# A third context buffer for a two-layer cross-attention kernel, and keys projected from two-part operands

**Profiler page.** One profiled execution on the slowest core, in us unless ns is written; L12 is line 12 of the kernel. 1 busy time (PEld: TensorE's weight loads), 2 busy tenths in 40 slices (PEclk: granted clock), 3 DMA queues, 4 the chain that ended last, 5 costly groups with the idle time before them and its releaser, 6 DMA issues.

```text
span 846.3 us, 22303 instructions
## 1 busy us (share of the span) xinstructions
PE 768.5 (91%) x7992; PEld 598.0 (71%) x7992; DVE 579.5 (68%) x1773; ACT 472.5 (56%) x1012; POOL 213.7 (25%) x212
## 2 busy tenths in 40 slices
PE   4879999999999888889997699999999998888996
PEld 2547777777767665579985477777777676577995
DVE  4867777777777776865545778788888678564332
ACT  2455666566655566346663366566666565644553
POOL 2553222123232314700006452332321111000000
PEclk9999999999999999999999799999999999899999
DMA  8898887868777913723326998698789796000001
GB/s 194 168 231 208 170 167 160 163 150 175 168 165 153 210 29 111 204 88 120 120 78 134 184 185 177 156 194 187 156 198 188 156 199 140 2 1 1 19 20 39
DMA packets 153754, 117.85 MB, mean 139 GB/s; under 512 B 81564, under 2 KB 145160, under 8 KB 153640
## 3 DMA queue, kind: packets, MB, share of 16 engines
q1 hardware_dynamic: 146400, 107.93, 58.4%
q0 software_dynamic: 4096, 6.57, 3.2%
q10 hardware_dynamic: 3152, 1.96, 1.0%
HBM read 76.17 MB, written 38.30 MB: 135 GB/s over the span
## 4 chain that ended last, share of the span: by engine, by line
PE 61%; DVE 10%; SPq 9%; DMA 8%; ACT 5%; issue 5%; ACTq 1%; POOL 1%; DVEq 0%; POOLq 0%
PE ps L1961 20%; PE ps L2105 7%; PE ps L2079 6%; PE ps L2128 6%; PE ps L2138 5%; DMA scr_q<-qp 4%; PE ps L2162 3%; SPq L477 3%; PE ps L2124 3%; DVE mx L1578 2%; ACT prob L1016 2%; SPq L460 2%; DMA QS<-scr_q 2%; DVE ps L1574 1%; PE ps L2399 1%
## 5 line engine op out<-in xcount | busy, mean ns | idle before, releaser
L1016 ACT ACTIVATE prob<-ps 128x400 f32<-128x400 f32 (+1 forms) x384 | 182.5, 500 | 90.0 <-PE ps L2128 83.9
L2105 PE MATMUL ps<-KS,QS 96*100 96x361 bf16 x512 | 164.9, 338 | 16.9 <-DMA QS<-scr_q 5.0
L1574 DVE CUSTOM_DVE_ANT_0 ps<-ps,biasq 100x361 f32<-100x361 f32 x256 | 135.4, 543 | 50.1 <-PE ps L2105 46.4
L1578 DVE TENSOR_REDUCE mx<-ps 100x1 f32<-100x361 f32 x256 | 126.8, 528 | 41.3 <-PE ps L2105 40.5
L2128 PEld LDWEIGHTS ps<-QS,KS 98*128 98x128 bf16 x1536 | 108.9, 100 | 50.5 <-issue 9.0
L2128 PE MATMUL ps<-QS,KS 98*128 98x100 bf16 x1536 | 133.6, 210 | 7.0 <-ACT prob L1016 4.6
L2079 PE MATMUL ps<-cT,wk 128*128 128x361 f32 x256 | 96.7, 488 | 7.8 <-PEq L2370 6.8
L2105 PEld LDWEIGHTS ps<-KS,QS 96*100 96x100 bf16 x512 | 63.5, 126 | 52.2 <-DVE mx L1578 15.8
L726 POOL TENSOR_TENSOR kp<-kr,kp 128x722 bf16<-128x722 f32 x32 | 48.7, 1521 | 179.7 <-ACT kp L987 179.4
L2138 PE MATMUL ps<-prob,V 128*17 128x100 f32 (+1 forms) x3072 | 79.6, 251 | 0.2 <-ACT xT L907 0.2
L2138 PEld LDWEIGHTS ps<-prob,V 128*17 128x17 f32 (+1 forms) x3072 | 64.4, 98 | 12.7 <-issue 9.3
(11 more groups left out here) (225 smaller groups left out, 1600.3 us busy)
## 6 DMA issues: line engine op xcount, KB each, us to landing
scr_k<-kp SPq DMA_DIRECT2D x93, 180.5 KB, 4.8
KS<-scr_k SPq DMA_DIRECT2D x62, 270.8 KB, 3.7
cT<-in_ctxT SPq DMA_DIRECT2D x32, 361.0 KB, 4.7
KS<-scr_k SPq DMA_DIRECT2D x62, 180.5 KB, 4.1
QS<-scr_q SPq DMA_DIRECT2D x60, 150.0 KB, 4.4
KS<-scr_k SPq DMA_DIRECT2D x62, 90.2 KB, 4.3
scr_q<-qp SPq DMA_DIRECT2D x42, 100.0 KB, 4.8
xg<-scr_x SPq DMA_DIRECT2D x32, 128.0 KB
```

Of the source, the lines that this page charges most:

```text
L1016: nc.scalar.activation(prob[0:KROWS[t], t, hg, :], ps[0:KROWS[t], c % 2, 0:HQ * S], ACT.Exp).then_inc(a["exp"], 1)
L1574: nc.vector.tensor_tensor_reduce(ps[0:S, banks[h % len(banks)], 0:S2], ps[0:S, banks[h % len(banks)], 0:S2], biasq[p][:, :], 1.0, -3.0e38, ...
L1578: nc.vector.reduce_max(mx[:, h:h + 1], ps[0:S, banks[h % len(banks)], 0:S2], axis=AX.X).then_inc(a["max"], 1)
L2105: mm(ps[0:S, banks[h % len(banks)], 0:S2], QS[p][0:SROWS, h, :], KS[p][0:SROWS, h * S2:(h + 1) * S2], start=True, stop=True).then_inc(a["s ...
```

**Starting point.**

- time, median of 3 runs: 854.06 us (851.41 to 854.3)
- the profiled execution: 848.49 us, its span 846.3 us
- PE busy: 768.5 us (91%)
- PE weight load busy (overlaps PE): 598.0 us (71%)
- VectorE (DVE) busy: 579.5 us (68%)
- ScalarE (ACT) busy: 472.5 us (56%)
- GpSimd (POOL) busy: 213.7 us (25%)
- chain that ended last, by engine: PE 61%, DVE 10%, SyncE's queue (SPq) 9%, DMA 8%, ACT 5%, issue 5%
- key projections (line 2079), all: 256 instructions, 96.7 us busy

**Reference program.**

```python
def attention(x, ctx, mask):          # 16 heads of 16; layer 1 has no mask
    q, k, v = split(x @ Wq + bq), split(ctx @ Wk + bk), split(ctx @ Wv + bv)
    scores = einsum('bhqd,bhkd->bhqk', q, k) / sqrt(16)
    attn = softmax(where(mask, -1e15, scores))
    return merge(einsum('bhqk,bhkd->bhqd', attn, v)) @ Wo + bo

x = x + tanh(g_xattn[0]) * attention0(layernorm(x), ctx, mask)
x = x + tanh(g_ffn[0])   * ffn0(layernorm(x))    # shared expert + top 2 of 8 experts, 256 -> 192 -> 256
x = x + tanh(g_xattn[1]) * attention1(layernorm(x), ctx)
x = x + tanh(g_ffn[1])   * ffn1(layernorm(x))    # 256 -> 1024 -> 256 with a low-rank expert term
```

**Modification.** There are three context buffers, taken in turn (n mod 3) instead of two; to make room, the two layers share one place for each attention weight. The load of context b+4 is issued in step b, after the same event as that of b+3 was before (the values of b+1 are projected). ScalarE and VectorE split context b+4 in step b (before: b+2). The keys of contexts 4 to 15 are projected from the high and low parts with the three products of `split_mm`, over 362 columns instead of 361; the keys of contexts 0 to 3 as before. The key weights are split too, once in each layer. Ahead of the steps, context 2 is loaded without a wait, and context 3 ahead of the loads of keys and queries of sequence 1 and of the query store that follows.

```diff
 SBANKS0 = (2, 3, 0, 1)
+NCTX = 3
+NRAW = 4
 K2_AT = ((3, 5), (7, 8))
...
         overlay("context_place",
-                [(f"cT{p}", [P, KT, NKT * P], F32) for p in range(2)] + [(f"wv{l}", [P, KT, D], F32) for l in range(2)],
-                [(f"cTl{p}", [P, KT, NKT * P], F32R) for p in range(2)] + [(f"wvl{l}", [P, KT, D], F32R) for l in range(2)])
-        cT, cTl = ([T[f"{n}{p}"] for p in range(2)] for n in ("cT", "cTl"))
-        cTh = [asb(f"cTh{p}", [P, KT, NKT * P], F32R) for p in range(2)]
-        wvh = asb("wvh", [P, KT, D], F32R)
-        wvl = [T[f"wvl{l}"] for l in range(2)]
-        for l in range(2):
-            w_attn[l]["v"] = T[f"wv{l}"]
+                [(f"cT{p}", [P, KT, NKT * P], F32) for p in range(NCTX)] + [("wv", [P, KT, D], F32)],
+                [(f"cTl{p}", [P, KT, NKT * P], F32R) for p in range(NCTX)] + [("wvl", [P, KT, D], F32R)])
+        cT, cTl = ([T[f"{n}{p}"] for p in range(NCTX)] for n in ("cT", "cTl"))
+        cTh = [asb(f"cTh{p}", [P, KT, NKT * P], F32R) for p in range(NCTX)]
+        wvh, wkh, wkl = (asb(n, [P, KT, D], F32R) for n in ("wvh", "wkh", "wkl"))
+        wvl = T["wvl"]
+        w_attn["v"] = T["wv"]
         mx = asb("mx", [S, H])
...
         def v_parts(l, n):
-            return START + l * (B + 1) + n + 2
+            return START + l * (B + 2) + n + 3
 
         def ctx_width(l, n):
-            return NKT * P if l == 0 and isinstance(n, int) and n < 2 else S2
+            return NKT * P if l == 0 and n < NCTX else S2
 
...
 
-                    sp.wait_ge(a["v_ready"], START + 2 * (n - 1))
+                    sp.wait_ge(a["v_ready"], START + 2 * (n - NCTX + 1))
                     sp.sem_inc(s_held, 1)
-                sp.dma_start(cT[p][:, :, 0:S2], io["ctxT"][n]).then_inc(d["ctx"][p], 16)
+                sp.dma_start(cT[n % NCTX][:, :, 0:S2], io["ctxT"][n]).then_inc(d["ctx"][p], 16)
 
...
             def step(l, b, u, i, has_ctx, has_k, weights=None):
-                if has_ctx and b > 0:
-                    ctx_load(l, b + 3, 1 - u, False)
+                if b + 4 < B:
+                    ctx_load(l, b + 4, u, False)
                 if l == 1 and u == 0 and 2 <= b <= 12:
...
                     first_queries(l, 1)
-                    ctx_load(l, 2, 0, False)
-                    sp.dma_start(w_attn[0]["o"][:, :, :], io["L0_xattn_Wo"].rearrange("(k p) n -> p k n", p=P)).then_inc(s_wa[0]["o"], 16)
+                    ctx_load(l, 2, 0, True)
+                    sp.dma_start(w_attn["o"][:, :, :], io["L0_xattn_Wo"].rearrange("(k p) n -> p k n", p=P)).then_inc(s_wa[0]["o"], 16)
                     restore_rows(l)
...
                     first_queries(l, 0)
-                    ctx_load(l, 2, 0, False)
+                    ctx_load(l, 2, 0, True)
                     first_queries(l, 1, (1, 2))
                     k_store(l, 1)
                     q_store(l, 0)
+                ctx_load(l, 3, 1, False)
                 for half in range(2):
                     k_load(l, 1, half)
                     q_load(l, 1, half)
                 if l == 0:
                     small_vectors()
                 max_load(l, 0, 0)
-                ctx_load(l, 3, 1, False)
                 k_store(l, 2)
...
                 act.wait_ge(sd["ctx"][p], 16 * (idx + 1))
-                c = ctx_width(l, n)
+                c, p = ctx_width(l, n), n % NCTX
                 nc.scalar.activation(cTh[p][:, :, 0:c], cT[p][:, :, 0:c], ACT.Copy).then_inc(sc_hi, 1)
 
             def split_first(l):
 
                 act.wait_ge(s_wa[l]["v"], WATTN[l])
-                nc.scalar.activation(wvh[:, :, :], w_attn[l]["v"][:, :, :], ACT.Copy).then_inc(sc_hi, 1)
+                nc.scalar.activation(wvh[:, :, :], w_attn["v"][:, :, :], ACT.Copy).then_inc(sc_hi, 1)
+                act.wait_ge(s_wa[l]["k"], WATTN[l])
+                nc.scalar.activation(wkh[:, :, :], w_attn["k"][:, :, :], ACT.Copy).then_inc(sc_hi, 1)
                 ctx_high(l, 0, 0, l * IB)
...
                     score_pair((b - 4) // 2)
-                if has_2:
-                    ctx_high(l, b + 2, u, i + 1)
                 if not has_b:
...
                     norm(F1N, 1)
+                if b + 4 < B:
+                    ctx_high(l, b + 4, u, i + 2)
                 if has_k:
...
                 k_second(l, 2)
+                ctx_high(l, 2, 0, l * IB + 1)
                 if l == 0:
...
                     pair_second(1)
+                ctx_high(l, 3, 1, l * IB + 1)
                 step(l, 0, 0, l * IB, False, True, True, True)
...
                 dve.wait_ge(sc_hi, v_parts(l, -1))
-                nc.vector.tensor_tensor(wvl[l][:, :, :], w_attn[l]["v"][:, :, :], wvh[:, :, :].bitcast(F32),
+                nc.vector.tensor_tensor(wvl[:, :, :], w_attn["v"][:, :, :], wvh[:, :, :].bitcast(F32),
+                                        ALU.subtract).then_inc(sc_lo, 1)
+                nc.vector.tensor_tensor(wkl[:, :, :], w_attn["k"][:, :, :], wkh[:, :, :].bitcast(F32),
                                         ALU.subtract).then_inc(sc_lo, 1)
 
             def ctx_low(l, n, p):
                 dve.wait_ge(sc_hi, v_parts(l, n))
-                dve.wait_ge(sa[l]["k_ready"], START + KT * (n + 1))
-                c = ctx_width(l, n)
+                if n < NRAW:
+                    dve.wait_ge(sa[l]["k_ready"], START + KT * (n + 1))
+                c, p = ctx_width(l, n), n % NCTX
                 nc.vector.tensor_tensor(cTl[p][:, :, 0:c], cT[p][:, :, 0:c], cTh[p][:, :, 0:c].bitcast(F32),
...
                     k_rest(l, b + 3, 0)
-                if has_2:
-                    ctx_low(l, b + 2, u)
+                if b == 0:
+                    ctx_low(l, 3, 1)
+                if b + 4 < B:
+                    ctx_low(l, b + 4, u)
                 if has_k:
...
                     pair_rest(1, 7)
+                ctx_low(l, 2, 0)
                 if l == 1:
...
                 a, d = sa[l], sd
-                if m == 0 and 0 in ks:
+                if m == 0 and 0 in ks and n < NRAW:
                     pe.wait_ge(d["ctx"][p], 16 * (idx + 1))
...
                     pe.wait_ge(a["v_copied"], START + m + 1)
+                if n >= NRAW and m == 0 and 0 in ks:
+                    pe.wait_ge(sc_lo, v_parts(l, n))
+                cols = slice(m * P, (m + 1) * P)
                 for k in ks:
-                    x = mm(ps[:, key_bank(l, n, m), 0:S2], w_attn[l]["k"][:, k, m * P:(m + 1) * P], cT[p][:, k, 0:S2],
-                           start=k == 0, stop=k == KT - 1)
+                    if n < NRAW:
+                        x = mm(ps[:, key_bank(l, n, m), 0:S2], w_attn["k"][:, k, cols], cT[n % NCTX][:, k, 0:S2],
+                               start=k == 0, stop=k == KT - 1)
+                    else:
+                        c = n % NCTX
+                        x = split_mm(ps[:, key_bank(l, n, m), 0:S2 + 1], (wkh[:, k, cols], wkl[:, k, cols]),
+                                     (cTh[c][:, k, 0:S2 + 1], cTl[c][:, k, 0:S2 + 1]), k == 0, k == KT - 1)
                 if KT - 1 in ks:
...
                 rows = slice(t * P, (t + 1) * P)
-                x = split_mm(ps[:, 4 + t // 2, (t % 2) * D:(t % 2 + 1) * D], (cTh[p][:, k, rows], cTl[p][:, k, rows]),
-                             (wvh[:, k, :], wvl[l][:, k, :]), k == 0, k == KT - 1)
+                c = n % NCTX
+                x = split_mm(ps[:, 4 + t // 2, (t % 2) * D:(t % 2 + 1) * D], (cTh[c][:, k, rows], cTl[c][:, k, rows]),
+                             (wvh[:, k, :], wvl[:, k, :]), k == 0, k == KT - 1)
                 if t > 0 and k == KT - 1:
```

More of the change, by code:

```diff
@@ L87, in build @@
         iota8 = sb("iota8", [S, E])
-        w_attn = [{n: sb(f"w{n}{l}", [P, KT, D]) for n in "qko"} for l in range(2)]
+        w_attn = {n: sb(f"w{n}", [P, KT, D]) for n in "qko"}
         bq4 = [sb(f"bq4_{l}", [P, KT]) for l in range(2)]
@@ L329, in build @@
         NBIAS = 16 * 5
-        NSETUP = 7
+        NSETUP = 5 + NCTX
         NSTEPPED = NPAIR - 1
@@ L513, in later_weights @@
                 for n in "kqvo":
-                    sp.dma_start(w_attn[1][n][:, :, :], io[f"L1_xattn_W_{n}"].rearrange("(k p) n -> p k n", p=P)).then_inc(s_wa[1][n], 16)
+                    sp.dma_start(w_attn[n][:, :, :], io[f"L1_xattn_W_{n}"].rearrange("(k p) n -> p k n", p=P)).then_inc(s_wa[1][n], 16)
                 sp.dma_start(WgA[:, :, 0:E1 * R1], io["loraAT"].rearrange("(k p) n -> p k n", p=P)).then_inc(s_wf[1], 16)
@@ L866, in _ @@
         def _(act):
-            w0 = [w_attn[0][n] for n in "kqv"]
+            w0 = [w_attn[n] for n in "kqv"]
             act.dma_start(w0[0][:, :, :], io["L0_xattn_Wk"].rearrange("(k p) n -> p k n", p=P)).then_inc(s_wa[0]["k"], 16)
@@ L935, in scale_q @@
                 act.wait_ge(s_wa[l]["q"], WATTN[l])
-                nc.scalar.activation(w_attn[l]["q"][:, :, :], w_attn[l]["q"][:, :, :], ACT.Copy, scale=SCALE).then_inc(s_wq[l], 1)
```

(11 more changed lines are left out.)

**Effect.** Run time stayed within half a per cent, down by 0.45%.

| | before | changed |
|---|---|---|
| time, median | 851.54 us (18 runs, 845.73 to 855.5) | 848.61 us (18 runs, 841.88 to 852.18) |
| ratio | | 0.9955, 95% interval 0.9936 to 0.9974 |
| the profiled execution, its span | 848.49 us, 846.3 us | 849.1 us, 847.3 us |

By the ratio the change takes 3.8 us off 851.5 us (interval 2.2 to 5.4); the two medians differ by 2.9 us. The first pair of traces can't be subtracted as a whole: the execution recorded of the kernel before was 3 us faster than its median, and that of the changed kernel lies at its median. So the traces are read stretch by stretch.

The account below looks back on a forecast made before the run. TensorE was taken to bound the steps of both layers. Gains of 4.8 us in layer 0 and about 3.5 in layer 1, less 1 us for splits, plus 1 us back, gave about 8 us less: 846 us, 839 to 854 in 8 cases of 10.

Parts of the forecast that it names:

- the half per cent: Whole kernel: faster by over 0.5% was given chance 0.70, within 0.5% 0.19, slower by over 0.5% 0.11.
- TensorE bounds the steps: Steps of both layers: TensorE busy 59.43 of 60 us in layer 0, 76.20 of 80 us in layer 1.
- The size of the product: Key projection, contexts 4 to 15: about 2.0 us a context instead of 2.43, saving 0.4 us each.
- VectorE has room: Steps of both layers: VectorE has room, so TensorE's saving is nearly all gained in layer 0, mostly in layer 1.
- The term of layer 0: Layer 0's steps: 12 contexts at 0.4 us saved on the keys count in full, 4.8 us gained.
- Layer 1: Layer 1's steps: about 3.5 us gained, as some steps wait for queries going by way of DRAM.
- The start: Ahead of the first step: added splits cost 1 us; SyncE's queue, no longer held by context 2's load, may return 1 us.
- The strongest way to the other side: Steps: context b+4 lands late by 0.8 us in most, ScalarE holds back exponentials, TensorE waits; ends at about 860 us.

**Why the prediction was right in its sign and too large.**

The kernel was forecast 8 us faster, at 846 us out of 854; it became 3.8 us faster (ratio 0.9955, interval 0.9936 to 0.9974), 848.61 us in the median. The time lay in the forecast range, in part by luck: the kernel before took 854.06 us in the three runs that the forecast started from and 851.54 in 18, so a gain of less than half the forecast one still ended 2.6 us from the 846. But 0.45% is just less than the half per cent for which a chance of 0.70 was given.

**The main cause of the outcome** is the form of the key projection. Three float32r products of 362 columns in place of one plain float32 product of 361 make TensorE's keys 0.48 us a context shorter (1.96 against 2.44 us on the chain of waits), in 12 contexts of each layer. With the plain form put back alone (on the high parts of the operands), all else of the change kept, the kernel took 854.55 us, ratio 1.0006 (0.9979 to 1.0033), and layer 0's even steps 17.15 us, as in the kernel before; with the new form they take 16.94. (A step is the work on one sequence; its length was read in steps 8, 10 and 12 of one trace.)

**Where the other half of it went**: the forecast said that TensorE bounds the steps while VectorE and ScalarE have room, and counted 0.4 us a context in full in layer 0. The size of the product was right (forecast 2.0 us, measured 1.96). The step that failed is that VectorE has room. Its busy share, 46.34 of 60 us, is an average over the step; in the last third, where the keys are projected, its maxima of the next sequence run nearly without a gap (from 221.00 to 224.00 us of the changed kernel's trace none is over 0.05 us), and TensorE needs them turned for the next step right behind the keys. Before the change the maxima were ready 0.07 us ahead of the weight load of their transpose. With shorter keys TensorE is there before them: the transpose went from 0.09 to 0.25 us on the chain of waits. With the transpose put one score tile later the kernel took 842.56 us, ratio 0.9898, and the step lost exactly those 0.16 us (16.94 to 16.78). With the plain keys the same later transpose brought nothing (ratio 1.0006). So the new form is worth 0.21 us a step in layer 0 as the change leaves it and 0.37 us with the wait out of the way; what takes the last 0.11 of the 0.48 us was not tested. The term of layer 0 was forecast at 4.8 us; 12 steps of 0.21 make 2.5. (From the first to the fifteenth step's output the two pairs of traces show 3.5 and 1.0 us less; in the second pair one step of the changed kernel took 18.47 us against 16.88 in its first trace.)

**Layer 1** was forecast at 3.5 us, the loss put down to queries that go by way of DRAM. Twelve steps of 0.23 us make 2.8, and the two pairs of traces show 3.6 and 3.3 us less from the first to the fifteenth step. The size was about right, the reason only in part: the even steps lose a part to the same wait for maxima. TensorE's weight load of the transpose waited for VectorE 14 times in this layer, 4.9 us in all, and twice, 2.2 us, before the change; the later transpose gives 0.28 us a step back, and only 0.08 with plain keys.

**The start** was forecast at zero: 1 us for the added splits, 1 us back for a queue that no longer waits. On one chip the first step's output came 2.39 us later in the changed kernel (76.45 against 74.06 us), 1.5 us of it in two waits: 0.65 us where ScalarE now splits the key weights before it copies the normalised rows, 0.88 us where VectorE splits context 2 before the query remainders. Another 0.4 us was there before either split, and 0.5 us came in the first step at a lower granted clock. Nothing came back that a trace shows. The steps' 2.5 and 2.8 us less 2.4 us lost here make 2.9 us, within the interval of the 3.8 us measured (2.2 to 5.4). The 2.4 us is from one pair of traces, and what the splits cost ahead of layer 1 is hidden in the scatter told below. The earlier contexts, the third buffer and these splits are together worth +0.5 us (between -1.8 and +2.8) by the kernel with plain keys; the parts of this can't be told apart further.

**The strongest way to the other side** was that a context, loaded and split in one step, comes late and holds ScalarE. It did not come about: no idle time is recorded ahead of any of ScalarE's 32 high parts of contexts, before or after the change.

A first pair of traces would have misled. It shows the changed kernel 5.06 us late at the first step and another 3 us late between the layers (174.38 against 177.39 us from the last step of layer 0 to the first of layer 1). A second trace of each shows 181.41 us for the kernel before and 178.15 for the changed one, 3 us the other way. Those 3 us can't be put down to the change.

**What to carry to other kernels.**

When an engine is nearly always busy, look at the wait that would come second before you count a saving in full: at which instruction does it next take something from another engine, and by how much was that ready ahead of time in the trace before? Here the answer was 0.07 us, though the other engine was 77% busy on average. A placement that is free at one speed of its neighbours (the transpose) should be looked at again after each saving. And compare steady steps with steady steps, as stretches ahead of the loop and between loops vary by several microseconds from one execution to the next.

**What the hardware showed.**

- A plain float32 product of 361 columns takes 0.61 us and is recorded twice; three float32r products of 362 columns take 0.49 us, at the full granted clock. The Trainium skill's page "FP8 and Floating Point Precision", section "TensorE Precision Notes", says that true FP32 makes four passes, high and low parts each with each. This case agrees: 0.61 us is about four times the 0.150 us of 361 columns at 2.4 GHz, and leaving out one product of four gave 0.49, 80% rather than 75%.
- Ahead of the first step the granted clock was at half (1.2 GHz) in some traces and not in others. Eight instructions of the second query projection took 2.95 us in the first trace of the kernel before, where the granted clock from 24 to 27 us was 1.00, and 5.60 us in its second, where it was 0.50. In the changed kernel they took 5.08 and 5.70 us, at 0.50 and 0.59. TensorE had waited 1.20, 1.07, 1.50 and 1.72 us just ahead of them. The 2.65 us between the two traces of one kernel is nearly the 2.9 us by which its first output varies; the stretches around it add and give back about a microsecond each. Why the clock is low in one execution and not in the next is not shown.
